# A fused three-layer kernel: the first expert's weights split and the table of blocks made in the first layer's last item, one weight split moved to VectorE in the last layer

## The edit

Buffers: `high_w`, `low_w` and the table's small tiles are allocated at the top, so that the attention layer can write them; `high_w` lies over tiles that the attention layer no longer needs in its last item. In the pipeline period that has only the last item left, ScalarE makes the six high parts of expert 0 ahead of its `x2_norm`, GpSimd makes the low parts of pieces 0 and 2 ahead of `x2_power` and of piece 4 behind it, and VectorE those of pieces 1, 3 and 5 behind `x2_stats`. Before, VectorE made 0 and 2, and GpSimd 1, 3, 4 and 5. VectorE computes the table after its last item, in the attention block. In the expert block all of this goes, with the waits on it. In the memory layer the low part of the gate weights goes from GpSimd to VectorE.

```diff
+HIGH_AT = 71680
+def first_low(to_engine, g, piece):
+    at = place_of(0, piece)
+    return to_engine.tensor_tensor(g["low_w"][:, at], g["first_raw"][:, at.start - FIRST_AT:at.stop - FIRST_AT],
+                                   g["high_w"][:, at].bitcast(F32), ALU.subtract)
...
+        FIRST_ORDER, FIRST_POOL, FIRST_DVE = (0, 2, 1, 3, 4, 5), (0, 2, 4), (1, 3, 5)
...
+            def first_expert_low(pieces):
+                for piece in pieces:
+                    pool.wait_ge(first_high, FIRST_ORDER.index(piece) + 1)
+                    first_low(nc.gpsimd, g, piece).then_inc(first_split, 1)
...
                 work(r, first_norm)
+                if s is None and e is not None:
+                    first_expert_low(FIRST_POOL[:2])
                 work(e, x2_power)
+                if s is None and e is not None:
+                    first_expert_low(FIRST_POOL[2:])
...
+            def first_expert_high():
+                act.wait_ge(g["first_raw_in"], 16 * (CC + 1))
+                for half in range(HALVES):
+                    act.wait_ge(lo_done[half], done(B - 1))
+                    act.wait_ge(y_ps[half], done(B - 1))
+                for piece in FIRST_ORDER:
+                    at = place_of(0, piece)
+                    nc.scalar.copy(g["high_w"][:, at], g["first_raw"][:, at.start - FIRST_AT:at.stop - FIRST_AT]).then_inc(first_high, 1)
...
                 work(s, keys_turned, 1)
+                if s is None and e is not None:
+                    first_expert_high()
                 work(e, x2_norm)
...
                 work(e, residual2)
                 work(e, x2_stats)
+                if s is None and e is not None:
+                    first_expert_low()
...
             pipeline(dve, period, scale_first, lambda: dve.wait_ge(loaded, n_loads))
+            step(nc.vector.scalar_tensor_tensor(count_i[:, :], g["next"][:, :], P - 1.0, g["consts"][:, REGION0:REGION0 + E0],
+                                                ALU.add, ALU.subtract))
...
@@ the expert block @@
             for s in every:
                 sp.sem_inc(s, 1)
-            sp.wait_ge(table, BASE_STEPS)
...
-            pool.wait_ge(table, TABLE_STEPS)
-            for piece in FIRST_POOL:
-                pool.wait_ge(high_made, FIRST_ORDER.index(piece) + 1)
-                low_part(nc.gpsimd, 0, piece).then_inc(split, 1)
+            pool.sem_inc(split, PIECES)
...
-            act.wait_ge(g["first_raw_in"], 16 * (CC + 1))
-            for piece in FIRST_ORDER:
-                nc.scalar.copy(high_w[:, place_of(0, piece)], first_raw(piece)).then_inc(high_made, 1)
...
-            step(nc.vector.scalar_tensor_tensor(count_i[:, :], g["next"][:, :], P - 1.0, g["consts"][:, REGION0:REGION0 + E0],
-                                                ALU.add, ALU.subtract))
...
-            for piece in FIRST_DVE:
-                dve.wait_ge(high_made, FIRST_ORDER.index(piece) + 1)
-                low_part(nc.vector, 0, piece).then_inc(first_split, 1)
...
-            pe.wait_ge(table, TABLE_STEPS)
...
-            pe.wait_ge(first_split, len(FIRST_DVE))
...
@@ the memory block @@
-            def gate_low():
-                pool.wait_ge(high_made, 2)
-                low_part(gateT_parts, gateT[:, :, :]).then_inc(low_made, 1)
...
-            pipeline(pool, period, product_low, gate_low, up_low)
+            pipeline(pool, period, product_low, None, up_low)
...
             def up_weights():
+                dve.wait_ge(high_made, 2)
+                nc.vector.tensor_tensor(gateT_parts[1][:, :, :], gateT[:, :, :], gateT_parts[0][:, :, :].bitcast(F32), ALU.subtract) \
+                    .then_inc(gate_low, 1)
                 dve.wait_ge(ready, 2)
```

More of the change, by code:

```diff
@@ L86, with place_of @@
 FIRST_AT = DOWN_AT[0]
+HIGH_AT = 71680
+def place_of(e, piece):
+    at = UP_AT[e] + piece * PIECE if piece < UPS else DOWN_AT[e] + (piece - UPS) * PIECE
+    return slice(at, at + PIECE)
+def first_low(to_engine, g, piece):
+    at = place_of(0, piece)
+    return to_engine.tensor_tensor(g["low_w"][:, at], g["first_raw"][:, at.start - FIRST_AT:at.stop - FIRST_AT],
+                                   g["high_w"][:, at].bitcast(F32), ALU.subtract)
 def done(i, n=1, k=0):
@@ L248, in attention_layer @@
         scattered = sem("scattered")
+        table = sem("table")
+        first_high = sem("first_high")
+        first_split = sem("first_split")
+        FIRST_ORDER, FIRST_POOL, FIRST_DVE = (0, 2, 1, 3, 4, 5), (0, 2, 4), (1, 3, 5)
         scatter_held = sem("scatter_held")
@@ L830, in x2_stats, with first_expert_low @@
                 minus_mean(2).then_inc(x2_step, 1)
+            def first_expert_low():
+                for piece in FIRST_DVE:
+                    dve.wait_ge(first_high, FIRST_ORDER.index(piece) + 1)
+                    first_low(nc.vector, g, piece).then_inc(first_split, 1)
             def residual3(s):
@@ L898, in _, with step @@
             pipeline(dve, period, scale_first, lambda: dve.wait_ge(loaded, n_loads))
+            count_i, whole, first, gap, owner, skip, base, owner_i, base_i, up_i, last_i, turns_i = [
+                g[n] for n in "count_i whole first gap owner skip base owner_i base_i up_i last_i turns_i".split()]
+            steps = 0
+            def step(ins):
+                nonlocal steps
+                steps += 1
+                ins.then_inc(table, 1)
+                dve.wait_ge(table, steps)
@@ new lines, in _ @@
+            step(nc.vector.scalar_tensor_tensor(count_i[:, :], g["next"][:, :], P - 1.0, g["consts"][:, REGION0:REGION0 + E0],
+                                                ALU.add, ALU.subtract))
+            step(nc.vector.tensor_scalar(count_i[:, :], count_i[:, :], -P, None, ALU.bitwise_and))
+            step(nc.vector.tensor_scalar(whole[:, :], count_i[:, :], float(P), None, ALU.max))
+            nc.vector.tensor_scalar(gap[:, :], whole[:, :], -1.0, float(N), ALU.mult, ALU.add)
+            step(nc.vector.tensor_copy(first[:, 1:2], whole[:, 0:1]))
@@ new lines, in _ @@
+            for e in range(2, E0):
+                step(nc.vector.tensor_tensor(first[:, e:e + 1], first[:, e - 1:e], whole[:, e - 1:e], ALU.add))
+            starts = g["consts"][:, STARTS:STARTS + BLOCKS]
+            nc.vector.tensor_scalar(owner[:, 0, :], starts, first[:, 1:2], None, ALU.is_ge)
+            for e in range(1, E0):
+                last = nc.vector.scalar_tensor_tensor(skip[:, e - 1, :], starts, first[:, e:e + 1],
+                                                      gap[:, e - 1:e].to_broadcast([P, BLOCKS]), ALU.is_ge, ALU.mult)
@@ new lines, in _ @@
+            step(last)
+            for e in range(2, E0):
+                nc.vector.scalar_tensor_tensor(owner[:, (e - 1) % 2, :], starts, first[:, e:e + 1], owner[:, e % 2, :], ALU.is_ge, ALU.add)
+                step(nc.vector.tensor_tensor(base[:, e - 1, :], starts if e == 2 else base[:, e - 2, :], skip[:, e - 2, :], ALU.add))
+            owned = owner[:, (E0 - 2) % 2, :]
+            nc.vector.tensor_copy(owner_i[:, :], owned)
+            step(nc.vector.tensor_tensor(base[:, E0 - 1, :], base[:, E0 - 2, :], skip[:, E0 - 2, :], ALU.add))
@@ new lines, in _ @@
+            step(nc.vector.tensor_copy(base_i[:, :], base[:, E0 - 1, :]))
+            for lane in range(LANES):
+                nc.vector.tensor_scalar(turns_i[:, lane, 1:E0], first[:, 1:E0], float(2 * LANES * P - (lane + 1) * P), None, ALU.add)
+            nc.vector.tensor_scalar(up_i[:, :], owned, float(UP), float(UP_AT[0]), ALU.mult, ALU.add)
+            step(nc.vector.tensor_scalar(last_i[:, :], owned, 3.0, float(UP_AT[3] - (3 * UP + UP_AT[0]) % WEIGHTS), ALU.is_ge, ALU.mult))
+            nc.vector.tensor_scalar(turns_i[:, :, 1:E0], turns_i[:, :, 1:E0], -LANES * P, None, ALU.bitwise_and)
@@ L900, in _ @@
+            step(nc.vector.tensor_scalar(up_i[:, :], up_i[:, :], WEIGHTS - 1, None, ALU.bitwise_and))
+            nc.vector.tensor_scalar(turns_i[:, :, 1:E0], turns_i[:, :, 1:E0], 1.0 / (LANES * P), None, ALU.mult)
+            step(nc.vector.tensor_tensor(up_i[:, :], up_i[:, :], last_i[:, :], ALU.add))
         @block.tensor
@@ L1163, in shared @@
     g["first_raw"] = nc.alloc_sbuf_tensor_at("first_raw", [P, WEIGHTS - FIRST_AT], F32, offset=g["weights_at"] + 4 * FIRST_AT)
+    g["high_w"] = nc.alloc_sbuf_tensor_at("high_w", [P, WEIGHTS], F32R, offset=HIGH_AT)
+    g["low_w"] = nc.alloc_sbuf_tensor_at("low_w", [P, WEIGHTS], F32R, offset=g["weights_at"])
+    for name, shape, dt in (("count_i", [P, E0], I32), ("whole", [P, E0], F32), ("first", [P, E0], F32), ("gap", [P, E0], F32),
+                            ("owner", [P, 2, BLOCKS], F32), ("skip", [P, E0 - 1, BLOCKS], F32), ("base", [P, E0, BLOCKS], F32),
+                            ("owner_i", [P, BLOCKS], I32), ("base_i", [P, BLOCKS], I32), ("up_i", [P, BLOCKS], I32),
+                            ("last_i", [P, BLOCKS], I32), ("turns_i", [P, LANES, E0], I32)):
+        g[name] = sb(name, shape, dt)
     return g
```

(38 more changed lines are left out.)

## The computation

```python
def _moe(x, ln_w, ln_b, router_w, expert_wv, expert_proj):
    h = _layernorm(x, ln_w, ln_b)
    logits = h @ router_w
    expert_idx = jnp.argmax(logits, axis=-1)
    E = router_w.shape[-1]
    out = jnp.zeros_like(x)
    for e in range(E):
        gv = h @ expert_wv[e]
        gate_raw, value = jnp.split(gv, 2, axis=-1)
        y = gate_raw * jax.nn.sigmoid(gate_raw) * value @ expert_proj[e]
        out = out + jnp.where((expert_idx == e)[..., None], y, 0.0)
    return out
```

## Baseline

| what | before |
|---|---|
| time, median of 3 runs (lowest to highest) | 817.12 us (816.01 to 820.16) |
| the profiled execution: its time, its span | 812.09 us, 810.3 us |
| TensorE busy, share of the span | 671.8 us, 83% |
| VectorE, ScalarE, GpSimd busy | 510.3, 311.9, 255.5 us |
| mean granted TensorE clock | 0.926 |
| 349.0 to 366.0 us, end of the attention layer | TensorE busy 6.39 us, VectorE 6.30, ScalarE 2.11, GpSimd 0.92 |
| VectorE's last instruction there ends; GpSimd's last scatter is issued | 365.65 us; 368.81 us |
| 373.1 to 387.0 us, start of the expert layer | TensorE busy 1.35 us, VectorE 13.29, ScalarE 5.78, GpSimd 9.61 |
| 387.0 to 592.0 us, expert layer | TensorE busy 190.79 us, granted clock 0.98 |
| 596.0 to 640.0 us, start of the memory layer | TensorE busy 29.64 us, granted clock 0.70 |
| 640.0 to 810.0 us, rest of the memory layer | TensorE busy 155.52 us, granted clock 0.99 |

### Profiler output for the unedited kernel

How to read it: one execution, slowest core, us unless ns; L and a number is a source line. 1 busy time by engine, 2 the same in 40 slices (tenths; PEclk the granted TensorE clock), 3 DMA queues, 4 the chain that set the end, 5 groups by cost and what they waited for, 6 DMA issues and landing times. The chain is left out here.

```text
span 810.3 us, 15060 instructions
## 1 busy us (share of the span) xinstructions
PE 671.8 (83%) x5000; PEld 518.3 (64%) x5001; DVE 510.3 (63%) x1158; ACT 311.9 (38%) x536; POOL 255.5 (32%) x283
## 2 busy tenths in 40 slices
PE   1458999998999998950898999998956899999985
PEld 1246666666666666530777888887745677777764
DVE  3567596989879884435565444446424677777651
ACT  2224656474555556512222222221114344434441
POOL 2231414242424233014573000045227443433200
PEclk9988889999989999665899999999957999999999
DMA  8392000010410000002980000076010011101000
GB/s 213 100 351 87 14 15 26 14 39 0 154 40 14 2 14 15 1 14 68 331 290 26 26 26 26 26 247 208 20 33 27 27 39 39 32 21 38 27 15 27
DMA packets 50824, 55.29 MB, mean 68 GB/s; under 512 B 19264, under 2 KB 46816, under 8 KB 48992
## 3 DMA queue, kind: packets, MB, share of 16 engines
q1 hardware_dynamic: 41184, 30.86, 12.5%
q0 software_dynamic: 7200, 23.07, 8.5%
q10 hardware_dynamic: 2400, 0.84, 0.5%
HBM read 39.30 MB, written 15.47 MB: 68 GB/s over the span
## 5 line engine op out<-in xcount | busy, mean ns | idle before, releaser
L1448 DVE TENSOR_TENSOR act_rows<-act_rows,eps 128x512 f32<-128x512 f32 x38 | 26.1, 688 | 78.3 <-PE eps L1502 58.7
L1500 PE MATMUL eps<-high_w,ehT_high 128*128 x152 | 62.6, 412 | 15.5 <-DVE ehT_low L1440 12.3
L1501 PE MATMUL eps<-low_w,ehT_high 128*128 x152 | 60.8, 400 | 0.0
L1502 PE MATMUL eps<-high_w,ehT_low 128*128 x152 | 60.8, 400 | 0.0
L805 DVE TENSOR_REDUCE qs<-ps_att 128x4 fp32r<-128x1024 f32 (+1 forms) x48 | 55.2, 1215 | 2.7 <-PE ps_att L1007 2.7
L568 ACT ACTIVATE probs<-ps_att 128x1024 f32<-128x1024 f32 x48 | 47.8, 1019 | 21.4 <-PE ps_att L1029 21.3
L1261 POOL TENSOR_TENSOR low_w<-raw_w,high_w 128x1024 fp32r<-128x1024 f32 x18 | 43.0, 2417 | 30.4 <-DMA raw_w<-in_L_ffn_expert_wv 16.6
L435 POOL TENSOR_TENSOR qk<-rope_a,rope_b 128x512 f32<-128x512 f32 x16 | 20.8, 1297 | 96.7 <-DVE rope_b L795 96.7
L1369 ACT ACTIVATE act_rows<-eps 128x512 f32<-128x512 f32 x38 | 22.8, 600 | 70.7 <-PE eps L1502 70.6
L1500 PEld LDWEIGHTS eps<-high_w,ehT_high 128*128 128x128 f32 x152 | 29.3, 192 | 24.3 <-issue 17.9
L1521 PE MATMUL eps<-high_w,actT_high 128*128 x152 | 40.1, 300 | 3.9 <-issue 2.8
(11 more groups left out here) (323 smaller groups left out, 1905.3 us busy)
## 6 DMA issues: line engine op xcount, KB each, us to landing
slots<-zeros SPq DMA_DIRECT2D x1, 8576.0 KB, 27.8
high_w<-in_L_ffn_expert_wv POOLq DMA_DIRECT2D x6, 1024.0 KB, 8.8
raw_w<-in_L_ffn_expert_wv POOLq DMA_DIRECT2D x6, 1024.0 KB, 12.8
high_w<-in_L_ffn_expert_proj POOLq DMA_DIRECT2D x3, 1024.0 KB, 6.9
raw_w<-in_L_ffn_expert_proj POOLq DMA_DIRECT2D x3, 1024.0 KB, 8.9
rows<-slots SPq DMA_DIRECT2D x19, 128.0 KB, 2.1
slots<-out_rows SPq DMA_DIRECT2D x19, 128.0 KB, 1.7
ctx_in<-in_ctx SPq DMA_DIRECT2D x8, 256.0 KB, 2.8
```

The lines of the kernel that those rows point to most:

```text
L1500: nc.tensor.matmul(to, hT_high[lane][:, cc, :], high_w[:, these], start=cc == 0, stop=False)
L1501: nc.tensor.matmul(to, hT_high[lane][:, cc, :], low_w[:, these], start=False, stop=False)
L1502: last = nc.tensor.matmul(to, hT_low[lane][:, cc, :], high_w[:, these], start=False, stop=cc == CC - 1)
```

## Expected

TensorE was taken to stand idle at the starts of the expert and last layers and to be busy in between. -8.4 + 0.8 - 0.8 = -8.4 us, from 817.1 to 808.7 us, range 805.0 to 813.0.

## On the chip

Slower: a run takes 1.3% more time than it did.

| what | before | after |
|---|---|---|
| time, median of 4 runs (lowest to highest) | 816.57 us (812.94 to 820.16) | 827.49 us (824.71 to 829.11) |
| ratio, 95% interval | | 1.013 (1.0077 to 1.0183) |
| the profiled execution: its time, its span | 812.09 us, 810.3 us | 829.11 us, 827.3 us |
| TensorE busy; mean granted clock | 671.8 us; 0.926 | 681.3 us; 0.904 |
| VectorE, ScalarE, GpSimd busy | 510.3, 311.9, 255.5 us | 499.5, 312.2, 253.6 us |

A forecast was written before the change was run, and what follows sets the result against it.

The forecast's parts named there:

- An earlier start of the expert layer passes on to the end nearly whole: Expert layer: TensorE is busy 190.79 of 205 us from 387 to 592 us, so an earlier start shortens the whole kernel.
- The row loads go out 3.3 us sooner and the first matmul 8.4 us sooner: Expert layer's start: loads at about 374 instead of 377.3 us, first matmul near 378.6 instead of 387.0, 8.4 us earlier.
- The moved work costs 0.8 us in the last item of attention: First layer's last item: 0.8 us charged for contention around the power and the routing; the table is not charged.
- Start of the expert layer in sum: -7.6 us: Expert layer's start: matmuls 8.4 us earlier, less the 0.8 us charged for contention in the first layer's last item.
- The gate weights' split on VectorE gives 0.8 us: Last layer: GpSimd's 1.30 us low part leaves the chain for VectorE's idle time; 0.8 us credited, as gather descriptors may slow.
- The strongest way to the other side: Last item stretched 5 us, layer's end delayed 3 us by the table, expert start near 382; about 820 us; slower: chance 0.03.

## Afterwards

### Why the prediction was wrong

The main cause of the slower kernel is a wait that the change made: by taking the first expert's weight splits out of the start of the expert layer, it let GpSimd issue the next expert's weight fetch (six transfers of 1,024 KB) while SyncE was still issuing the last layer's weight loads. These took 24.8 us to issue instead of 7.7, the rows of the second turn (the second pair of row blocks) stand behind them in the same queue, and TensorE waited 14.8 us for those rows. From the first expert matmul to the last layer it took 220.5 us instead of 209.0. With GpSimd's fetch held back until SyncE had issued its loads, and all else as changed, the kernel took 812.4 us against 818.8 for the kernel before beside it. With SyncE's order turned so that the rows come ahead of the loads, and all else as changed, the kernel took 810.3 us, against 827.5 for the change and 818.8 for the kernel before beside it. With only the fetch put ahead of the splits in the kernel before, it took 824.8 against 818.8, of which later splits account for some 3 us. The rest of the sum in the traces is 4.3 us won at the start of the expert layer and 4.2 us lost in the last layer, where the clock of the last item was lower; that loss goes with the move of the gate weights' split, and its cause is open.

- **An earlier start of the expert layer passes on to the end nearly whole, since TensorE is busy there for 190.79 of 205 us.** This is the step that failed. The first expert matmul did come sooner, counted from the end of attention, but the stretch behind it grew by 11.5 us, all of it idle time of TensorE, and where 8.4 us less were forecast the kernel took 10.9 us more. The sum had no term for the transfers that a freed GpSimd issues sooner. A high busy share says that TensorE was fed in the old order of issues; it doesn't say that the feeding survives when another engine's transfers move. The low parts on GpSimd had also kept the fetch out of the way of SyncE's loads.
- **The row loads go out 3.3 us sooner and the first matmul 8.4 us sooner, counted from the layer's entry.** Right in kind, too large. From the last scatter's issue to the first row load took 8.2 us instead of 9.5; I had reckoned with 6.2. Taking the 5.3 us that lay between that scatter and the layer's entry before, some 2.9 us are left for SyncE's own start, which the table had hidden, where I had allowed 0.9; that is an estimate and no run parts it. From the load to the first matmul took 5.5 us instead of 9.7, where 4.6 were forecast.
- **The moved work costs 0.8 us in the last item of attention.** It cost 1.2 us, read at the issue of the last scatter. ScalarE's copies and GpSimd's first pieces fitted as forecast, and VectorE's three pieces were done in 3.5 us, where 3.7 to 6.8 were forecast, before the router's answer. The delay is in GpSimd's power, which took 1.63 us beside VectorE's first low part, against 0.72 before; the product behind it took 0.53 against 0.20. The Trainium skill, SBUF — State Buffer, "Who interferes with whom", says that a VectorE instruction with two inputs in SBUF contends with a GpSimd instruction that reads SBUF; this trace agrees, with 1.63 against 0.72 us. The table cost nothing that shows: it ended at 376.8 us, and the first row load was issued 6.0 us later.
- **Start of the expert layer in sum: -7.6 us.** Measured -4.3 us, from 37.8 to 33.5 us between the last attention matmul and the first expert matmul, and the same within 0.2 us in all four traces with the moved work.
- **The gate weights' split on VectorE gives 0.8 us.** At the first query matmul it gave 0.6 us (0.2 us in the kernel with the rows ahead of the loads), but the layer as a whole lost. With that move alone in the kernel before, the time was 819.5 against 815.8 us, ratio 1.005 (1.001 to 1.009). In four of four traces with the move the last item's down matmuls began at the lower clock level (3.00 to 3.50 us for eight), and in three of three without it they ran at the full one (2.00 us). The last layer was longer by 2.4 to 5.6 us over all pairs of such traces. These are single profiled executions, one of each kernel. Why the clock stays low in the last item with this move was not settled.
- **The strongest way to the other side was named as a stretched last item, a late table and slow code loading, ending at 820.** The first layer's last item did stretch, by 1.2 us and not by 5, and the table was done at 376.8 us, 2.2 us after the last scatter's issue began. The first row load came 2.0 us later after that scatter than reckoned, and whether code loading has a part in that no run shows; but the first expert matmul still came 4.3 us sooner after attention, so this way does not explain the loss. The transfers that GpSimd's earlier freedom would trigger were not among the ways that were weighed, though the source showed the fetch directly behind the removed work and the trace showed SyncE's loads just ahead of it.

### What to carry to other kernels

When work is taken off an engine that also issues transfers, find what it issues next, and lay the new time of that issue beside the other queues. Here it needed to be no more than 8 us off to hold up a queue for 17 us. Put the transfer that the busiest engine needs next ahead of bulk loads that nobody needs soon, in the same queue: that turned a loss of 1.3% into a gain of 1.0%, without touching the moved work.

### What the runs showed of the hardware

Issuing a transfer is not a fixed cost. The two loads of `up_raw`, 256 KB each, took 1.02 us to issue in SyncE's queue in the three traces where no fetch had begun, and 6.26 to 8.85 us in the four traces with GpSimd's six transfers of 1,024 KB under way; a load of 2 KB behind them took 0.97 us in the kernel before and 8.05 us in the kernel after. So here one queue's issues are held up by another queue's traffic. The Trainium skill, DMA: Bandwidth & Descriptors, "Queues, rings and completion order", says that each DMA engine takes turns between the queue rows it has work for, packet by packet. The traces fit such sharing, with 24.8 against 7.7 us for the 14 loads; how deep SyncE's queue could have run ahead no run here shows.

The clock of the last item differed between kernels with equal instructions there. Of its 24 up matmuls the last nine ran at the full level in the kernel before (0.28 us each), and none did in the kernel after (0.41 us each, but for the first). From the matmul that spreads the choice to the end of the span it was 11.7 us before and 14.6 after, which is 2.9 of the 4.2 us of the last stretch. Single executions of one kernel spread over some 12 us (812.9 to 824.5 us for the kernel before in one set of 13), so differences of half a per cent had to be read from stretches of the traces beside the medians.
